# Moving half of the gate projections of a state-space layer to later slots

**Profiler page.** How to read it: one execution, slowest core, us unless ns; L and a number is a source line. 1 busy time by engine, 2 the same in 40 slices (tenths; PEclk the granted TensorE clock), 3 DMA queues, 4 the chain that set the end, 5 groups by cost and what they waited for, 6 DMA issues and landing times. The chain is left out here.

```text
span 1686.1 us, 21587 instructions
## 1 busy us (share of the span) xinstructions
PE 1376.3 (82%) x7404; PEld 781.3 (46%) x7404; DVE 1037.7 (62%) x1564; ACT 815.8 (48%) x1130; POOL 588.4 (35%) x462
## 2 busy tenths in 40 slices
PE   4267587887887888774899997988887999999996
PEld 2022132243223324454534344232256888888886
DVE  2377996988698898236372642726466545455546
ACT  3557557745773653212485774767532222222221
POOL 3277786668575655120000000001112323323333
PEclk8576578999898799896999998999898999999998
DMA  5143432433243332000000000000032222223121
GB/s 168 46 140 108 159 133 82 135 122 114 81 151 109 116 125 79 0 20 1 2 1 2 1 2 3 1 2 30 4 115 59 84 87 92 88 60 89 59 62 56
DMA packets 67476, 117.66 MB, mean 70 GB/s; under 512 B 7712, under 2 KB 17184, under 8 KB 67360
## 3 DMA queue, kind: packets, MB, share of 16 engines
q1 hardware_dynamic: 67360, 116.19, 21.2%
HBM read 109.61 MB, written 6.55 MB: 69 GB/s over the span
## 5 line engine op out<-in xcount | busy, mean ns | idle before, releaser
L1242 ACT ACTIVATE probs<-banks 128x1024 f32<-128x1024 f32 (+3 forms) x320 | 269.1, 894 | 150.8 <-PE banks L1488 83.1
L224 POOL TENSOR_TENSOR h<-h,c_rep 128x1024 f32<-128x1024 f32 x128 | 302.3, 2362 | 65.1 <-DVE h L540 57.4
L540 DVE TENSOR_TENSOR_SCAN h<-decay,h_last,banks 128x512 f32<-128x512 f32 x256 | 324.8, 1269 | 0.0
L304 ACT ACTIVATE decay<-decay,a_rep 128x512 f32<-128x512 f32 x256 | 177.3, 717 | 122.5 <-DMA decay<-step_sizes 121.7
L1639 POOL TENSOR_TENSOR e_h_lo<-e_hid,e_h_hi 128x512 fp32r<-128x512 f32 x96 | 124.9, 1301 | 311.3 <-ACT e_h_hi L1666 311.3
L530 DVE TENSOR_TENSOR banks<-banks,b_rep 128x512 f32<-128x512 f32 x256 | 173.8, 679 | 93.0 <-PE banks L700 93.0
L1659 ACT ACTIVATE e_silu<-banks 128x512 f32<-128x512 f32 x96 | 57.4, 597 | 308.9 <-PE banks L1810 308.8
L1485 PE MATMUL banks<-qT,kT 128*128 128x512 bf16 (+3 forms) x640 | 169.8, 364 | 33.3 <-issue 19.7
L1701 DVE TENSOR_TENSOR e_gu<-e_silu,banks 128x512 f32<-128x512 f32 x96 | 66.0, 687 | 183.5 <-PE banks L1810 182.8
L700 PE MATMUL banks<-du_hi,pick 32*128 32x512 f32 x256 | 73.9, 579 | 110.1 <-DVE h L540 88.4
L1498 PE MATMUL banks<-probs,v_pad 128*32 128x512 f32 (+3 forms) x1280 | 153.2, 553 | 0.0
(11 more groups left out here) (253 smaller groups left out, 2707.1 us busy)
## 6 DMA issues: line engine op xcount, KB each, us to landing
decay<-step_sizes SPq DMA_DIRECT2D x256, 256.0 KB
e_c_ring<-routing_weights SPq DMA_DIRECT2D x64, 192.0 KB, 2.9
e_c_ring<-routing_weights SPq DMA_DIRECT2D x64, 128.0 KB, 3.0
step_sizes<-v SPq DMA_DIRECT2D x4, 1024.0 KB, 5.0
e_c_ring<-routing_weights SPq DMA_DIRECT2D x64, 64.0 KB, 2.5
gu_raw<-in_gu_wT_dram SPq DMA_DIRECT2D x4, 768.0 KB, 5.1
e_gu_raw<-in_gu_wT_dram SPq DMA_DIRECT2D x4, 768.0 KB, 5.2
x_tok<-in_x_dram SPq DMA_DIRECT2D x4, 512.0 KB, 7.7
```

Of the source, the lines that this page charges most:

```text
L224: pool.tensor_tensor(h[:, Q % HELD, j:j + 2, :], h[:, Q % HELD, j:j + 2, :], c_rep[:, c % 2:c % 2 + 1, :].broadcast_to([P, 2, CHUNK]), ALU ...
L304: act.activation(decay[:, K % DECAYS, :], decay[:, K % DECAYS, :], ACT.Exp, scale=a_rep[:, column(K)]).then_inc(s_exp, 1)
L540: dve.tensor_tensor_scan(h[:, Q % HELD, j, :], decay[:, K % DECAYS, :], banks[:, U + K % 4, :], h_last[:, column(K)], ALU.mult, ALU.add).t ...
L1242: act.activation(probs[:, u % RING, 2 * hp:2 * hp + 2, off:], banks[:, 2 * (w % 2):2 * (w % 2) + 2, off:], ACT.Exp).then_inc(s_exp, 1)
```

**Timings so far.**

- time, median of 3 runs: 1686.86 us (1684.27 to 1689.63)
- the profiled execution: 1687.92 us, span 1686.1 us
- busy over the span: PE 1376.3, DVE 1037.7, ACT 815.8, POOL 588.4 us
- DVE scan (L540): 256 times, 1269 ns each
- DVE drive (L530): 256 times, 679 ns each; 93.0 us idle before it, until PE's fill (L700)
- ACT table loads in front of a decay (L304), 50 to 680 us: 25, 32.1 us busy
- ACT table loads in front of a z silu (L403): 8, 10.3 us busy

**Computes.**

```python
xn = x * rsqrt(mean(x * x, -1) + EPS) * norm_w
x_inner, z = split(xn @ in_proj_w.T)            # 512 channels each
xc = silu(causal_conv4(x_inner) + conv_b)
B_p, C_p, dt = parts(xc @ x_proj_w.T)           # dt: softplus(dt * dt_w + dt_b)
for t in time:                                  # 512 channels x 16 states
    h = exp(dt_t * A) * h + (dt_t * u_t) * B_t  # u = xc
    y_t = sum_n(h * C_t) + D_param * u_t
y = y * silu(z)
out = y @ out_proj_w.T + x
```

**Change tried.** z is projected in slots 15, 17, 38 and 46 instead of 14, 15, 17 and 18. Slices 0 and 1 keep the two WORK banks and take their silus together in slot 19, with the first silus of the convolution. Slices 2 and 3 go through PRE and take theirs in slots 41 and 49, ahead of the MLP gates there. In slot 25 the convolution's last two silus now stand ahead of the first two gates.

```diff
@@ -400,7 +400,7 @@
                     act.wait_ge(s_zp, c * EK + e + 1)
                     if e == 0 and c:
                         act.wait_ge(s_op, c)
-                    act.activation(z_silu[:, e, :], banks[:, WORK + e % 2, :], ACT.Silu).then_inc(s_z, 1)
+                    act.activation(z_silu[:, e, :], banks[:, WORK + e if e < 2 else PRE, :], ACT.Silu).then_inc(s_z, 1)
 
                 def layer_norm(k, layer, signal):
                     act.wait_ge(s_ln, (k * 2 + layer + 1) * 4)
@@ -469,14 +469,11 @@
                             tap_products(c + 1, n // 3, n % 3)
                         if c >= 2 and u == 5:
                             layer_norm(c - 2, 1, s_keep)
-                        if u == 16:
-                            z_gate(c, 0)
-                            z_gate(c, 1)
                         if post and u == 18:
                             layer_norm(c - 1, 0, s_x1)
                         if u == 19:
-                            z_gate(c, 2)
-                            z_gate(c, 3)
+                            z_gate(c, 0)
+                            z_gate(c, 1)
                             if pre:
                                 inner(c + 1, 0)
                                 inner(c + 1, 1)
@@ -484,12 +481,15 @@
                             features1(c - 1)
                         if u in (25, 33, 41, 49):
                             n = (u - 25) // 8
+                            if pre and n == 0:
+                                inner(c + 1, 2)
+                                inner(c + 1, 3)
+                            if n >= 2:
+                                z_gate(c, n)
                             if post:
                                 gate(c - 1, 2 * n, WORK)
                                 gate(c - 1, 2 * n + 1, WORK + 1)
                             if pre and n == 0:
-                                inner(c + 1, 2)
-                                inner(c + 1, 3)
                                 keep_history(c + 1)
                         if pre and u == 27:
                             take_rows(c + 1)
@@ -796,6 +796,8 @@
                                 if d:
                                     pe.wait_ge(s_featT, (c + 1) * DK + 1)
                                 else:
+                                    if c:
+                                        pe.wait_ge(s_z, c * EK)
                                     pe.wait_ge(s_v, c + 1)
                                     pe.wait_ge(s_xn, c + 2)
                                 to_features(x_norm, d, PRE, s_xnT)
@@ -830,7 +832,7 @@
                                 d = u - 20
                                 if d == 0:
                                     pe.wait_ge(s_x1, c)
-                                pe.wait_ge(s_z, c * EK + 3 + d)
+                                pe.wait_ge(s_z, c * EK + 1 + d)
                                 to_features(row, d, WORK + d, s_x1T)
                             if u in GATE_SLOTS:
                                 n = GATE_SLOTS.index(u)
@@ -847,13 +849,15 @@
                                 if u == 56:
                                     pe.wait_ge(s_hid, (k + 1) * HK)
                                 down((u - 56) // 2, (u - 56) % 2)
-                        if u in (14, 15, 17, 18):
-                            e = (14, 15, 17, 18).index(u)
-                            if u == 14 and post:
+                        if u in (15, 17, 38, 46):
+                            e = (15, 17, 38, 46).index(u)
+                            if e == 0 and post:
                                 pe.wait_ge(s_res, c)
-                            if e >= 2:
-                                pe.wait_ge(s_z, c * EK + e - 1)
-                            project(c, EK + e, WORK + e % 2, s_zp)
+                            if e == 2 and pre:
+                                pe.wait_ge(s_v, c + 2)
+                            if e == 3:
+                                pe.wait_ge(s_z, c * EK + 3)
+                            project(c, EK + e, WORK + e if e < 2 else PRE, s_zp)
 
                 for c in range(CHUNKS):
                     turn(c)
```

**Outcome.** Run time stayed within half a per cent, down by 0.38%.

The kernel after takes 1680.07 us (median of 19 runs, 1674.97 to 1684.31) against 1685.22 us before (19 runs): a ratio of 0.9962 with a 95% interval of 0.9953 to 0.9972, 5.15 us less. Its profiled execution has a span of 1678.7 us against 1686.1.

A forecast was written before the change was run, and what follows sets the result against it. VectorE was taken to set the state-space stage's pace, losing time otherwise to waits for TensorE's fill. The terms, 12 + 2.5 - 2.5 = 12 us off 1686.9, gave 1675 us, range 1665 to 1684.

The forecast's parts named there:

- a wait taken out: State-space stage: the third z product no longer waits 10.2 us in three turns for ScalarE to empty its bank; gain 12 us.
- the silus' order: Convolution's silus ahead of the first gates: 2.5 us gained of TensorE's 3.4 us wait for them in two turns.
- the products moved: z products of about 2 us in slots 38 and 46: 0.4 us each, six times in turns 1 to 3, 2.5 us lost.
- the two thirds: Share of VectorE's 18.0 us of stalls beside the z product's wait, turns 1 to 3 by its count, expected back: 12 us.
- discount: Part of the 18.0 us not returning: layer norm, taps and GpSimd's additions lie behind; the first gate product awaits its features.
- The pair of table loads: Turn 0 gains a pair of table loads in slots where ScalarE has 11.4 us free, on no path; nothing charged.
- The way to the other side: Moved products delay fills where VectorE had no gap: 2 us, eight times, 16 us against 8 gained; 1695 us; slower: 0.06.

**Why the forecast of 12 us became 5.**

The forecast was 1675 us (1665 to 1684): faster by 12 us, as the sum of 12 us from a wait taken out, 2.5 us from the silus' order, and 2.5 us charged for the products moved. The time, 1680.07 us, lies in the range and on the forecast side, but the gain is less than half: 5.15 us in the first series, and 6.2 us in the state-space stage in each of two profiles. A second, smaller series had 10.8 us, near the forecast. How far the sum was off is thus not settled; that its terms were off is shown below. Stretches are given by turn, one for each of the four chunks, and by slot, 64 to a turn with one scan of VectorE in each. Their gains and losses are read from the start times of the same scan in two profiled executions, one of the kernel before and one of the other kernel.

**The main cause: most of what the wait gave back was waiting for something else.** TensorE's wait for a z silu went, and VectorE's three stalls beside it shrank from 18.0 to 5.1 us, 12.9 us, close to the two thirds that the forecast counted. The step that failed is to enter those two thirds as the net. In turn 0, VectorE was 7.0 us ahead by slot 20 and level again by slot 16 of the next turn, with a stall of 6.62 us in the place of 3.13. The next chunk's convolution was not ready: GpSimd adds its taps, 1.27 us each, between state products of 2.36 us, ScalarE waits for these additions and comes late to the convolution's silus, and TensorE waits 2.54 us for the silus. With half of these additions left out, turn 0 kept 6.4 of the 7.0 us and the kernel took 1671.98 us.

Not all of this is the additions. TensorE's granted clock over slots 24 to 28 of turn 0 was 0.50 in the kernel after and 0.70 with half the additions. A kernel that differs from the kernel after only behind turn 0 (the moved z silus behind the gates, the silus in the old order; 1682.02 us) had 0.69 there, the same wait of 2.53 us, and kept 2.1 us of turn 0. An estimate from these three profiles, one execution each: 4.3 us of what turn 0 gave back hang on the additions, 2.5 on what else differed in that execution, TensorE's clock among it.

In turns 1 and 2, 3.9 and 4.0 us were won by slot 21, and 1.8 us of each went again at slot 23, where TensorE's transposes now wait for the z silus, 4.9 us instead of 1.3. The forecast named GpSimd's additions as a reason for its discount, but sized the discount as if the engines behind the wait had spare time in every turn. The trace of before had the sign: from 103 to 142 us GpSimd is busy 33.8 of 39 us, so this stretch could not shrink by 7 us; after the change as many instructions, 28 with 34.1 us of work, stand in 36 us.

**The charge for the moved products was too small and laid on the wrong thing.** It was 2.5 us (six times 0.4 us are 2.4), for TensorE's z products in slots 38 and 46 of turns 1 to 3. Turns 1 and 2 lost 1.7 us each in slots 44 to 48, and turn 0 lost 0.9 us behind slot 46, which is part of what it gave back: 4.3 us. Turn 3 lost nothing behind these products; 0.85 us went ahead of them, at slot 35, where a product of the MLP took 3.48 us instead of 1.98.

In turns 1 and 2 the products alone are not the cause: with the z silus put behind the gates and the products left where they are, the loss is 0.0 us. Nor is the z silu's place alone. The z silu of slot 41, ahead of two gates, makes TensorE wait 3.30 us for a gate instead of 2.81, and the product behind the wait then takes 2.78 us instead of 1.98, at a lower granted clock (0.83 against 1.00 over 10 us). But with half the tap additions left out the same wait of 3.30 us was followed in turn 1 by a product of 1.98 us, and 0.1 us was lost, and in turn 2 by one of 3.66 us, and 1.8 us was lost; with the z silus behind the gates and the old order, a wait of 2.80 us in turn 2 was followed by a product of 3.52 us, and 1.2 us was lost. So the loss follows TensorE's clock behind a wait of about 3 us. What decides the clock there stays open.

Putting the z silus behind the gates gave 1676.95 us, and the stage 9.5 us instead of 6.2. That is not the loss avoided: of 3.3 us saved in slots 44 to 48, 2.6 were lost again by slot 16 of the next turn, and 2.7 us came from turn 3, nearly all where the two kernels have the same instructions. That the two sums agree is luck.

The product of slot 38 cost nothing in turn 1: the lead stays at 5.0 us from slot 28 to slot 44. In turn 0 the product of slot 46 took 3.78 us, at the lower clock, and a stall of 0.83 us stands behind it; a charge of nothing was wrong there too. The pair of table loads added to that turn shows little cost: with half the additions left out the same loads are there, and turn 0 loses 0.2 us from slot 28 to slot 16 of the next turn. The forecast had called these loads free by ScalarE's 11.4 us of idle time, which it had read in turn 1.

**The order of the silus was under-sized at its spot, and worth nothing alone.** The forecast took 2.5 us. The step at slots 24 to 28 of turns 1 and 2 is 5.5 us with both parts, 3.4 with the order alone and 1.9 with z moved alone; there they nearly add up, in these executions. Yet the order alone took 1688.32 us against 1687.38. One place where its lead went is turn 3, which has the instructions of the kernel before: after equal waits of 2.75 and 2.73 us TensorE's clock came back later, and 1.8 us were lost. Why it came back later is not settled by these runs.

**The way to the other side**, fills delayed by the moved products for 16 us, did not come about: in slots 36 to 50 VectorE's longest stalls ahead of a drive, its product on the filled banks, are 0.83 us in turn 0 and 0.42 us in turn 2.

**The clock.** The forecast had no term for it. On the product of slot 43 its two levels (2.4 and 1.2 GHz) show as 1.98 and 3.78 us; with z moved alone the loss of that stretch is 3.0 us in the place of 1.7, after a wait that is the same within 0.01 us. The Trainium skill, "TensorE: Matmul & The Clock Gate", section "What's actually happening", says that the array's clock passes a gate with a full and a half rate, set by how busy TensorE has lately been; these durations agree.

**What to carry to other kernels.**

When a wait is taken out, ask what the other engines did while it lasted: if one of them was catching up, most of the freed time returns as a wait for it a few slots on, as the 7.0 us of turn 0 did. In a list that one engine runs in order, put the work nobody waits for soon behind the work that TensorE waits for: a 0.60 us silu ahead of a gate made TensorE wait 0.5 us longer. A wait of TensorE can cost more than itself, since the products behind it may run at the lower clock: the same product took 1.98, 2.78 or 3.78 us behind a wait of 3.3 us. And before a step of 1 or 2 us in a trace is put down to an edit, look whether stretches that the edit does not touch differ as much; here they did.

**What the runs showed of the hardware.**

After waits of TensorE of 3.30 and 3.31 us the same product took 1.98, 2.78 and 3.78 us in three kernels, and after waits of 2.80 and 2.81 us 3.52 and 1.98 us: what a wait costs through the clock depends on more than its length. In two executions of one kernel, compared scan by scan, the stretches from slot 16 of turn 0 on nevertheless took the same time within 0.1 us.

A switch of ScalarE's table costs the load and no more that these rows show. The kernel after, turn 1:

```profile
268.22 1.28 ACT L403 ACT_TABLE_LOAD   x1
...
269.52 1.09 ACT L403 ACTIVATE z_silu<-banks 128x512 f32<-128x512 f32 x2
```

The silu starts 0.02 us after the load's end, and the load 0.02 us after the tap product ahead of it (267.48 us and 0.72 us long). The Trainium skill, "ScalarE: Activation LUTs", section "What ACT_TABLE_LOAD costs", gives 1283 ns for the load, which agrees, and 1380 ns more for a drain, 2.66 us per switch; here a switch takes 1.3 us, and the measurement decides.
